# Unread TensorE products around the first transposes of both query stages

## What was changed

Products whose result nobody reads are added to TensorE's stream in both query stages, in front of the transposes of the first token half and behind them. In layer 0 they use the zeroed float32 tile: one of 256 columns behind the three of 512 that were there, and two of 256 behind the transposes. In layer 1 they use the high part of the first weight tile: nine of 512 columns ahead of the transposes, after a wait for that tile's first half, and five behind. All go to the last of the four projection banks, which a projection overwrites later. Nothing on another engine changes.

```diff
     def tensor(pe):
+        def keep_busy(width, products):
+
+            tile = warm if first else stream.tile(0)[0]
+            for _ in range(products):
+                nc.tensor.matmul(pbank[SLOTS - 1][:, 0:width], tile[:, 0:P], tile[:, 0:width], start=True, stop=True)
+
         if first:
             pe.wait_ge(warm_set, 1)
-            for i in range(3):
-                nc.tensor.matmul(pbank[SLOTS - 1][:], warm[:, 0:P], warm[:], start=True, stop=True)
+            keep_busy(UW, 3)
+            keep_busy(UW // 2, 1)
             pe.wait_ge(ident_loaded, 16)
+            ln.transpose(pe, 0)
+            keep_busy(UW // 2, 2)
         if ahead:
             lora.tensor(pe)
-        ln.transpose(pe, 0)
+            stream.wait_half(pe, 0, 0)
+            keep_busy(UW, 9)
+            ln.transpose(pe, 0)
+            keep_busy(UW, 5)
```

## The program it belongs to

```python
xn = _layernorm(x)                        # 256 x 512
q = (xn @ Wq).reshape(8, 32, 32, 128)     # Wq 512 x 4096
q = rms_norm(q, q_norm_w)                 # over the 128 of a head
```

## The kernel as it stood

| what | value |
|---|---|
| median of three runs | 1520.47 us |
| profiled execution | 1521.45 us, span 1519.3 us |
| TensorE matmuls (PE) busy | 1489.9 us, 98% of the span |
| VectorE / ScalarE / GpSimd busy | 58% / 48% / 20% |
| chain that ended last | 94% PE, 3% DVE, 1% ACT |
| first query stage, first transposes | at 8.21 us |
| second query stage, first transposes | at 763.03 us, PE idle 2.65 us before |
| 512-column products, start to start | 0.43 us where the granted clock is 0.50, 0.23 us where it is 1.00 |

### Its profile

One profiled execution on the slowest core, in us unless ns is written; L12 is line 12 of the kernel. 1 busy time (PEld: TensorE's weight loads), 2 busy tenths in 40 slices (PEclk: granted clock), 3 DMA queues, 4 the chain that ended last, 5 costly groups with the idle time before them and its releaser, 6 DMA issues.

```text
span 1519.3 us, 23647 instructions
## 1 busy us (share of the span) xinstructions
PE 1489.9 (98%) x8302; PEld 1270.0 (84%) x8302; DVE 876.1 (58%) x1638; ACT 732.9 (48%) x1357; POOL 311.4 (20%) x494
## 2 busy tenths in 40 slices
PE   8999999999999999999989999999999999998998
PEld 6888888888888888888668888888888888886887
DVE  6845455555555555768577545455454545676665
ACT  5634454544545455737356444444444444562443
POOL 2322222221222212023223212222122221101000
PEclk9999999999999999999999999999999999999999
DMA  8111000000100001457071000000000001242242
GB/s 327 49 66 34 13 26 19 19 26 12 38 12 26 19 20 63 165 178 254 1 277 59 22 8 28 14 14 21 7 28 12 15 21 43 87 156 90 84 166 97
DMA packets 29162, 99.37 MB, mean 65 GB/s; under 512 B 7024, under 2 KB 7536, under 8 KB 23504
## 3 DMA queue, kind: packets, MB, share of 16 engines
q1 hardware_dynamic: 29104, 98.60, 18.4%
HBM read 95.83 MB, written 2.75 MB: 65 GB/s over the span
## 4 chain that ended last, share of the span: by engine, by line
PE 94%; DVE 3%; ACT 1%; issue 1%; POOL 1%; DMA 0%; SPq 0%; POOLq 0%; ACTq 0%; DVEq 0%
PE g_kbanks L54 11%; PE g_kbanks L56 10%; PE g_kbanks L55 10%; PE g_vbank L54 9%; PE g_vbank L55 9%; PE g_vbank L56 9%; PE g_pobanks L1429 7%; PE g_pobanks L1417 4%; PE g_ktbank L1441 4%; PE g_sbank L1407 3%; PE g_sbank L54 2%; PE g_sbank L56 2%; PE g_sbank L55 2%; PE g_pobanks L54 2%; PE g_pobanks L56 1%; PE g_pobanks L55 1%
## 5 line engine op out<-in xcount | busy, mean ns | idle before, releaser
L54 PE MATMUL g_kbanks<-c_wkv_lo_r,c_cT_hi 128*128 128x512 f32 x640 | 262.2, 410 | 2.0 <-DVE c_cT_lo_r L379 0.9
L56 PE MATMUL g_kbanks<-c_wkv_hi,c_cT_lo_r 128*128 128x512 f32 x640 | 250.4, 391 | 0.0
L55 PE MATMUL g_kbanks<-c_wkv_hi,c_cT_hi 128*128 128x512 f32 x640 | 249.8, 390 | 0.0
L54 PE MATMUL g_vbank<-c_wkv_lo_r,c_cT_hi 128*128 128x512 f32 x512 | 200.4, 391 | 0.0
L55 PE MATMUL g_vbank<-c_wkv_hi,c_cT_hi 128*128 128x512 f32 x512 | 200.0, 391 | 0.0
L56 PE MATMUL g_vbank<-c_wkv_hi,c_cT_lo_r 128*128 128x512 f32 x512 | 199.8, 390 | 0.0
L56 PEld LDWEIGHTS g_kbanks<-c_wkv_hi,c_cT_lo_r 128*128 128x128 f32 x640 | 120.1, 188 | 26.3
L54 PEld LDWEIGHTS g_kbanks<-c_wkv_lo_r,c_cT_hi 128*128 128x128 f32 x640 | 120.5, 188 | 24.6 <-issue 2.0
L55 PEld LDWEIGHTS g_kbanks<-c_wkv_hi,c_cT_hi 128*128 128x128 f32 x640 | 120.7, 189 | 20.8
L56 PEld LDWEIGHTS g_vbank<-c_wkv_hi,c_cT_lo_r 128*128 128x128 f32 x512 | 96.1, 188 | 20.6
L54 PEld LDWEIGHTS g_vbank<-c_wkv_lo_r,c_cT_hi 128*128 128x128 f32 x512 | 96.2, 188 | 18.6
(11 more groups left out here) (527 smaller groups left out, 3559.6 us busy)
## 6 DMA issues: line engine op xcount, KB each, us to landing
c_cT_lo<-in_ctx SPq DMA_DIRECT2D x64, 256.0 KB, 2.5
c_wkv_lo<-in_l_wo SPq DMA_DIRECT2D x16, 1024.0 KB, 4.8
g_stage<-in_l_wq SPq DMA_DIRECT2D x15, 1024.0 KB, 5.6
e_stage<-in_e_w SPq DMA_DIRECT2D x20, 768.0 KB, 4.2
c_wkv_lo<-in_l_wkv SPq DMA_DIRECT2D x8, 1024.0 KB, 7.0
m_stage<-in_mix_ffn SPq DMA_DIRECT2D x10, 768.0 KB, 4.5
c_vlat<-vlat_dram SPq DMA_DIRECT2D x32, 64.0 KB, 1.9
m_tw_lo<-in_mix_out SPq DMA_DIRECT2D x1, 1792.0 KB, 7.3
```

Source lines behind the costliest of these rows:

```text
L54: nc.tensor.matmul(out, a[0], b[1], start=start, stop=False)
L55: nc.tensor.matmul(out, a[0], b[0], start=False, stop=False)
L56: return nc.tensor.matmul(out, a[1], b[0], start=False, stop=stop)
```

## Forecast, written ahead of the run

The prediction took the kernel to be bound by TensorE, busy for 98% of the span. Gains of 1.04 us (first query stage) and 1.48 us (second), about 2.5 us, gave 1518.0 us, range 1517.3 to 1519.8 us.

## Measured

New time over old: 0.9977, so close to no change.

Twenty runs of the changed kernel took 1518.57 us in the median (1516.15 to 1521.28 us), twenty runs of the kernel before 1521.93 us (1520.38 to 1523.39 us). The ratio is 0.9977, 95% interval 0.9971 to 0.9984, so 3.4 us less (2.4 to 4.4 us). The profiled execution of the changed kernel took 1520.50 us, with a span of 1518.4 us and a mean granted clock of 0.997: one of its slower ones.

What follows compares the result with a forecast made beforehand.

Steps and rivals of the forecast that it cites:

- The cause: Both query stages: added products in TensorE's idle time should hold the clock at 2.4 GHz where it was granted 0.50.
- That the products lie in idle time and delay nothing: Both query stages: added products need 2.1 of 2.65 us and 1.15 of 1.41 us (second), 0.85 of 1.41 us (first).
- The way to a slower kernel: First stage: products at half clock take 1.7 us in 1.41 us, clock falls in both stages, about 1520.9 us; slower 0.02.
- That the transposes of the second half set the gain: Both query stages: everything behind waits on these transposes; about 1.04 us won in the first, 1.48 us in the second.
- That TensorE-bound work passes the gain on: Behind both query stages: weight loads and splits have slack, so both gains reach the end, about 2.5 us.
- The sum of 2.5 us: Whole kernel: 1.04 us from the first query stage and 1.48 us from the second, about 2.5 us less.
- The price of a half-clock stretch: Projections in both query stages: six or seven products start 0.43 us apart instead of 0.23 us.
- The bound on the chance of "faster by over 0.2%": Whole kernel: over 0.2% means more than 3.04 us, more than both slow stretches hold; chance 0.10.
- The rival that the first stage's light filling might not hold the clock: First query stage: its light filling doesn't hold the clock, only about 1.5 us comes, 1519.0 us; no separate chance given.

## Review

### Why the prediction was right in its mechanism and short in its size

**The cause.** The kernel got faster because unread products streamed through TensorE in idle time keep its clock at 2.4 GHz into the first projection of both query stages. With the products narrowed to 8 columns, everything else the same, the kernel took 1522.26 us beside 1522.45 us of the kernel before (ratio 0.9999) and its mean granted clock was 0.9944; six runs of the changed kernel at full width on the same chip gave 0.9971 and 0.9990, against 0.9939 of the kernel before there. In the main comparison the ratio is 0.9977. In the profile of before the clock stood at 0.50 from 10.50 to 13.40 us and from 765.40 to 767.80 us; in that of after it is 1.00 in the same stretches. By the Trainium skill ("TensorE: Matmul & The Clock Gate", section "What's actually happening") "the default state is throttled, and activity releases the throttle"; the traces agree: the clock stayed at 1.00 where the products ran at full width, and fell where they were 8 columns wide.

**That the products lie in idle time and delay nothing** was right for both traces of the changed kernel. In the first, TensorE still waited 0.60 and 0.26 us behind the nine and the five, and 0.55 us behind those of the first stage. It didn't hold in every variant. The way to a slower kernel that the prediction named, first-stage products that run at half clock and overrun the gap of 1.41 us, was seen once: with only the products behind the transposes kept, the first stage was at half clock already, they took 1.6 us from their first start to the projection's, and the projection started 0.46 us later behind the transposes than in the kernel before.

**That the transposes of the second half set the gain** was right. For the first stage 1.04 us was forecast, bounded by the normalised operand. The profiled executions show 0.93 us (13.07 instead of 14.00 us), and TensorE did wait for that operand, by 0.35 us. (The 1.04 us count the 1.09 us from the operand's end at 12.91 us to 14.00 us, less 0.05 us that pass before the transposes start; 13.02 to 13.07 us in the changed kernel.) As the first transposes started 0.11 us later, the way from them was 1.04 us shorter (4.75 instead of 5.79 us), as forecast. For the second stage 1.48 us was forecast; the stage took 6.28 us instead of 7.61 us, 1.33 us less. The projection's first product to the second half's transposes took 2.20 us instead of 3.53 us; the forecast had counted nine products at 0.23 us, 2.05 us, and left out the 0.11 us by which the first of them starts further from the second (764.30 to 764.64 us).

**That TensorE-bound work passes the gain on** was right as far as the self-attention: of 2.13 us of lead behind the second stage 2.05 us were left some 610 us later. In the self-attention that pair of traces lost 1.06 us of it again, at half-clock stretches that the prediction left out.

**The sum of 2.5 us was the mis-sized term.** Measured are 3.4 us (2.4 to 4.4 us), and 4.4 us (2.6 to 6.2 us) when the changed kernel ran a second time, beside other runs of the kernel before, so 2.5 us lies at the low end of the first interval and just below the second. The price of a half-clock stretch was read from one execution of the kernel before, with one stretch of about 3.4 us in each stage. It is not a constant. With the second stage left as before (the run with the first stage's products alone) the clock was at 0.50 through 766 to 771 us and that stage took 8.54 us instead of 7.61 us; against 6.28 us with the products that is worth 2.3 us, not 1.3 us. In the first stage an execution without the products behind the transposes lost the clock before the transposes and took 8.50 us, 1.7 us more than 6.82 us. Each stage stands in three traces without added products, or with 8 columns of each: the first took 7.80, 7.81 and 7.81 us, the second 7.61, 7.70 and 8.54 us. That is 1.0 and 1.7 us more on average than with the products, 2.7 us together. That closes little of the distance to 3.4 us. The rest is shown by no trace; it is within the error, or the half-clock stretches of the self-attention have a part in it. The mean clocks can't tell the two apart. From 0.9939 to 0.9990, on the same chip, is 0.0051 x 1518 / 0.5 = 15.5 us less at half clock over the whole span, over twice the 2 x 3.4 us that the trace of before shows in the two stages, but the self-attention alone has 3.4 us in one trace and 10.2 us in another.

**The bound on the chance of "faster by over 0.2%" failed with it.** It was put at 0.10, with the argument that both slow stretches hold less than 3.04 us. The trace of before doesn't bear that out. Its two stretches at 0.50 in full, TensorE alone:

```profile
10.30:13.70 3.40, 3.40 (x8) 0.50 0.83 349
764.65:768.05 3.40, 2.95 (x7) 0.50 1.01 426
```

TensorE was busy for 3.40 and 2.95 us there, and half of that is 3.2 us, more than 3.04 us. (The second stretch also begins 0.45 us ahead of the first product, in the idle time, and not in that product as the prediction had it.) The time fell by 0.23%, with an interval of 0.16% to 0.29% that lies on both sides of the line. The range in us held the time by luck: the kernel before was 1.5 us slower in its twenty runs (1521.93 us) than in the three known (1520.47 us), and 3.4 us less than those three would be 1517.1 us, below the range.

**The rival that the first stage's light filling might not hold the clock** was not idle. In the two traces of the whole change the clock held; in the one with that stage's products alone it didn't. There the split of the first weight chunk started 1.3 us later, and the idle time ahead of the transposes was 1.93 us instead of 1.31 us; that the one caused the other fits the order of work on VectorE, but no run set it. The products are a fixed number against a gap that a transfer sets.

**What stays open.** How often the kernel before has the long and how often the short stretch can't be read, as timed runs leave a mean clock and no trace. The gains of the single stages (1.5 us for the first, 2.0 us for the second) carry errors of over 1 us each, so their split is not settled, nor whether the two stages account for the whole 3.4 us. The half-clock stretches of the self-attention, 3.4 to 10.2 us in the traces of all these kernels and untouched by the change, make nearly all of the 3.1 us between the two traces of the changed kernel; that they make most of the spread of its twenty runs (1516.15 to 1521.28 us) is likely and not shown. Filling them was not tried.

### What to carry to other kernels

Where TensorE waits twice in short succession with only a few transposes between, look at the granted clock of the stretch behind it: products into a free bank cost nothing as long as they end before the awaited operand, at half clock too. Narrow ones are no use: 17 products of 8 columns brought nothing here. Filling the gap ahead and the one behind is what was seen to hold the clock in both stages; with one of the two filled, the trace lost it in one stage or in both. Read the price of such a stretch from several traces and from the times of many runs, since both its length and its place change from one execution to the next. Where a wait of changing length sets the gap, as that for the first weights here, a fixed number of products is a guess at its length.

### What the runs showed of the hardware

- One program's executions differ in where the clock falls. The changed kernel ran 1389 to 1395 us at 0.50 in one execution and at 1.00 in the next, with the same work there to within 0.2 us of shift, and took 3.1 us more as a whole. The Trainium skill ("TensorE: Matmul & The Clock Gate", section "What's actually happening") says that the monitor's timing doesn't restart with a kernel; that fits, and no run here set it.
- The clock fell without one long idle stretch: in the first stage of the kernel before TensorE was idle for 1.41 us, made four transposes in 0.63 us and was idle for another 1.41 us, and the clock was at 0.50 from 10.3 us.
- Weight loads alone didn't hold the clock: nine products of 8 columns, spread over 1.06 us with weight loads throughout, and five more behind the transposes left the granted clock at 0.50 from 765.4 to 767.8 us, as in the kernel before.
- At the start the profile's granted clock reads 1.00, but the weight loads of the warming products take 0.34 us each, as in the stretches at 0.50 (0.33 us) and not as in those at 1.00 (0.19 us). In the trace of the changed kernel the same load goes from one to the other near 6 us, and the column shows no change there. So the column is not to be trusted ahead of that point. The weight loads (PEld) of the changed kernel, and the window:

```profile
5.74 0.34 PEld L540 LDWEIGHTS g_sbank<-c0q_warm 128*128 128x128 f32 x1 [0.52 <-issue]
6.42 0.19 PEld L540 LDWEIGHTS g_sbank<-c0q_warm 128*128 128x128 f32 x1 [0.34 <-issue]
...
0.00:5.00 5.00, 3.69 (x5) 1.00 0.53 124
```
